# A four-layer graph network on one core: first factor terms moved to ScalarE, x loads of phase two moved to SyncE, page counts read ahead of the page

## The edit

In the first table `fac` gets two buffers, each with its own semaphore for its stores. ScalarE writes the first term of all 16 columns, as copies with a constant scale, at the end of its turn, behind the copy of hT; it raises `begun`, on which VectorE waits before it adds the second terms. In phase two the loads of the old x go from GpSimd's instruction stream to SyncE's, to the head of the turn, ahead of the wait for the new x and its store. In `Visits.page` the count of groups is read before the wait for the page, and a no-op stands behind that wait.

```diff
--- before.py
+++ after.py
@@ -410,8 +410,9 @@
 
         assert depth <= R
 
+        groups = eng.value_load(self.meta[0:1, ds(pg + 1, 1)], min_val=0, max_val=PG // R - 2) + 2
         eng.wait_ge(self.page_loaded, pg * 32 + 32)
-        groups = eng.value_load(self.meta[0:1, ds(pg + 1, 1)], min_val=0, max_val=PG // R - 2) + 2
+        eng.nop(nofuse=True)
 
         def visit(first, off):
             return first + off, off % R, pg * PG + first + off
@@ -607,7 +608,7 @@
         sdh = sb("t_sdh", [P, 2, BATCH, H], BF16)
         sdf = sb("t_sdf", [P, BATCH, H])
         raw = sb("t_raw", [P, 2, FT, 9])
-        fac = sb("t_fac", [P, FT, NSH])
+        fac = sb("t_fac", [P, 2, FT, NSH])
         eft = sb("t_eft", [P, 2, EC, P])
         pT = ps("t_pT", [P, 1024])
         pw = ps("t_pw", [P, 3, 512])
@@ -617,11 +618,11 @@
         xl = [sem("t_xl0"), sem("t_xl1")]
         stored, chain, nchain, fchain = (sem(n) for n in ("t_stored", "t_chain", "t_nchain", "t_fchain"))
         efl, rawl = ([sem(f"t_{n}{r}") for r in range(2)] for n in ("efl", "rawl"))
-        facs = sem("t_facs")
+        facs = [sem("t_facs0"), sem("t_facs1")]
         plan = factor_plan(CG)
         TERMS = max(len(terms) for _, terms in plan)
         ev = {n: Event(sem("t_" + n)) for n in
-              ("varied", "rooted", "ready", "normed", "turned", "copied", "projected", "rowed", "ef_mm", "ef_out", "kept", "parted", "spread", "made")}
+              ("varied", "rooted", "ready", "normed", "turned", "copied", "projected", "rowed", "ef_mm", "ef_out", "kept", "parted", "spread", "made", "begun")}
 
         with nc.Block() as block:
             @block.sync
@@ -637,19 +638,21 @@
                         sp.dma_start(we[16 * t:16 * t + 16, H * t:H * t + H], WeT).then_inc(placed, 16)
                 ev["kept"].start(sp)
 
-                sp.sem_inc(facs, 16)
+                for r in range(2):
+                    sp.sem_inc(facs[r], 16)
                 with sp.Fori(0, STEPS // 2) as half:
                     i = half * 2
                     for r in range(2):
 
                         ev["made"].wait(sp, i + r)
-                        sp.dma_start(shx[:, ds((i + r) * (FT * NSH), FT * NSH)], fac[:].rearrange("p t j -> p (t j)"))\
-                            .then_inc(facs, 16)
+                        sp.dma_start(shx[:, ds((i + r) * (FT * NSH), FT * NSH)], fac[:, r].rearrange("p t j -> p (t j)"))\
+                            .then_inc(facs[r], 16)
                         ev["rowed"].wait(sp, i + r)
                         sp.dma_start(blocks_of(table0, i + r), row[:]).then_inc(stored, 16)
                         sp.wait_ge(stored, (i + r) * 16 + 16)
                         sp.sem_inc(ev["kept"].sem, 1)
-                sp.wait_ge(facs, STEPS * 16 + 16)
+                for r in range(2):
+                    sp.wait_ge(facs[r], STEPS * 8 + 16)
 
             @block.gpsimd
             def _(pool):
@@ -716,7 +719,7 @@
 
             @block.scalar
             def _(act):
-                for n in ("rooted", "normed", "copied", "ef_out"):
+                for n in ("rooted", "normed", "copied", "ef_out", "begun"):
                     ev[n].start(act)
                 def each(it, r):
                     root_scalar(nc, act, ev, it, 1, mv, s, epsc)
@@ -731,6 +734,12 @@
                     ev["turned"].wait(act, it)
                     ev["projected"].wait(act, it - 1)
                     nc.scalar.activation(hT[:], pT[:, 0:BC], ACT.Copy).then_inc(ev["copied"].sem, 1)
+                    act.wait_ge(rawl[r], (it - r) * 8 + 16)
+                    act.wait_ge(facs[r], (it - r) * 8 + 16)
+                    act.nop(nofuse=True)
+                    for col, terms in plan:
+                        ins = nc.scalar.activation(fac[:, r, :, col], raw[:, r, :, terms[0][0]], ACT.Copy, scale=terms[0][1])
+                    ins.then_inc(ev["begun"].sem, 1)
 
                 with in_one_block(nc, act, STEPS // 2) as half:
                     for r in range(2):
@@ -787,17 +796,13 @@
                         parts()
                         assert n.n == 2
 
-                        f = Chain(dve, fchain, it * TERMS)
-                        dve.wait_ge(rawl[r], (it - r) * 8 + 16)
-                        dve.wait_ge(facs, it * 16 + 16)
-
-                        for k in range(TERMS):
+                        ev["begun"].wait(dve, it)
+                        f = Chain(dve, fchain, it * (TERMS - 1))
+                        for k in range(1, TERMS):
                             for col, terms in plan:
-                                if k == 0:
-                                    ins = v.tensor_scalar(fac[:, :, col], raw[:, r, :, terms[0][0]], terms[0][1], None, ALU.mult)
-                                elif k < len(terms):
-                                    ins = v.scalar_tensor_tensor(out=fac[:, :, col], in0=raw[:, r, :, terms[k][0]], scalar=terms[k][1],
-                                                                 in1=fac[:, :, col], op0=ALU.mult, op1=ALU.add)
+                                if k < len(terms):
+                                    ins = v.scalar_tensor_tensor(out=fac[:, r, :, col], in0=raw[:, r, :, terms[k][0]], scalar=terms[k][1],
+                                                                 in1=fac[:, r, :, col], op0=ALU.mult, op1=ALU.add)
                             f(ins)
                         dve.sem_inc(ev["made"].sem, 1)
                     else:
@@ -1591,6 +1596,9 @@
                 def turn(now, last):
                     if now:
                         it, r = now
+                        if layer == 1:
+                            ev["xnew_"].wait(sp, it - 2)
+                            sp.dma_start(xin[:, r], blocks_of(xold, it)).then_inc(xl[r], 16)
                         ev["xnew_"].wait(sp, it)
                         sp.dma_start(blocks_of(xnew, it), xout[:, r]).then_inc(xstored[r], 16)
                     if last:
@@ -1645,11 +1653,6 @@
                     ev["hnew"].start(pool)
 
                     def turn(now, last):
-                        if now:
-                            it, r = now
-                            ev["xnew_"].wait(pool, it - 2)
-                            pool.nop(nofuse=True)
-                            pool.dma_start(xin[:, r], blocks_of(xold, it)).then_inc(xl[r], 16)
                         if last:
                             lt, lr = last
                             ev["ready"].wait(pool, lt)
```

## The program it belongs to

```python
h = jnp.maximum(_layernorm(x), 0.0)
x = x + _L0_gnn_ref(h, edge_index, edge_attr_16, ...)   # attention over the edges
h = jnp.maximum(_layernorm(x), 0.0)
x = x + _L1_gnn_ref(h, edge_index, edge_weight1, ...)   # weighted sum, gelu, gelu(h @ W.T + b)
h = jnp.maximum(_layernorm(x), 0.0)
x = x + _L2_gnn_ref(h, edge_attr_9, edge_index, ...)    # tensor product with 9 harmonics per edge
h = jnp.maximum(_layernorm(x), 0.0)
x = x + _L3_gnn_ref(h, ...)                             # mean of neighbours, two projections, batch norm
...
# inside _L2_gnn_ref: the harmonics of an edge are combined with constants CG
tmp = jnp.einsum('eui,ej,ijk->euk', x1[i1], x2[i2][:, 0, :], CG[p])
```

## The kernel as it stood

| | before |
|---|---|
| median of 3 runs | 9380.15 us (9370.28 to 9380.42) |
| profiled execution | 9408.54 us, span 9406.9 us |
| TensorE busy | 5214.3 us (55%) |
| VectorE busy | 5519.2 us (59%) |
| ScalarE busy | 2415.8 us (26%) |
| GpSimd busy | 6668.1 us (71%) |
| granted TensorE clock, mean | 0.734 of full speed |

### One profiled run, no edit

The page is one execution under the profiler, slowest core; times in us unless marked ns, Lnnn a source line. Parts: engine busy times, 40 slices in busy tenths (PEclk is TensorE's granted clock), DMA queues, the critical chain, the costliest instruction groups (busy, mean ns, idle before and its releaser), DMA issues. The chain is left out here.

```text
span 9406.9 us, 147577 instructions
## 1 busy us (share of the span) xinstructions
PE 5214.3 (55%) x37721; PEld 4633.7 (49%) x38033; DVE 5519.2 (59%) x16969; ACT 2415.8 (26%) x8210; POOL 6668.1 (71%) x6860
## 2 busy tenths in 40 slices
PE   5677777777523333333337777777773333333334
PEld 5566666666423333333336777777773333333333
DVE  6899999999842222222258888888884222222223
ACT  2566666666510000000023333333331000000001
POOL 2677777777457777777757777777774777777774
PEclk7899999999755555555558888888885665665666
DMA  5222222222222222222242222222224222222223
GB/s 197 61 52 52 52 52 52 52 52 52 66 76 52 52 53 52 52 52 52 52 105 59 58 59 59 59 59 59 58 54 108 53 53 53 53 53 53 53 53 106
DMA packets 485161, 587.52 MB, mean 62 GB/s; under 512 B 234979, under 2 KB 363559, under 8 KB 485069
## 3 DMA queue, kind: packets, MB, share of 16 engines
q0 software_dynamic: 227104, 500.09, 20.8%
q1 hardware_dynamic: 257742, 86.41, 3.7%
q10 hardware_dynamic: 224, 0.10, 0.0%
HBM read 520.64 MB, written 65.45 MB: 62 GB/s over the span
## 5 line engine op out<-in xcount | busy, mean ns | idle before, releaser
L485 POOL DMA_INDIRECT s_rows<-table,s_slots x3328 | 3182.2, 956 | 1079.4 <-issue 1002.4
L1347 PE MATMUL s_pagg<-s_hot,s_rows 128*128 128x128 f32 x6656 | 1544.6, 426 | 2712.6 <-DMA s_rows<-table,s_slots 2712.6
L1347 PEld LDWEIGHTS s_pagg<-s_hot,s_rows 128*128 128x128 f32 x6656 | 1438.4, 328 | 2818.8 <-issue 2818.8
L485 POOL DMA_INDIRECT a_rows<-table,a_slots x1664 | 1643.4, 988 | 577.8 <-issue 493.0
L485 POOL DMA_INDIRECT p_rows<-table,p_slots x1664 | 1603.2, 963 | 520.3 <-issue 506.9
L1331 DVE TENSOR_TENSOR sums<-sums,s_pagg 128x128 f32 x416 | 120.2, 289 | 2832.5 <-PE s_pagg L1347 2832.5
L1516 PE MATMUL p_pagg<-p_hot,p_prod 128*128 128x128 f32 (+1 forms) x9984 | 1457.0, 318 | 563.5 <-issue 507.9
L1516 PEld LDWEIGHTS p_pagg<-p_hot,p_prod 128*128 128x128 f32 (+1 forms) x9984 | 1422.1, 221 | 598.4 <-issue 598.4
L1116 DVE TENSOR_REDUCE a_tmax<-a_pz 128x4 f32<-128x512 f32 x1664 | 1134.7, 686 | 16.5 <-PE a_pz L922 6.7
L922 PE MATMUL a_pz<-a_partsT,a_pick 96*128 96x128 bf16 x6656 | 664.2, 223 | 129.4 <-DVE a_tmax L1116 73.7
L1424 ACT ACTIVATE p_prod<-p_rows,p_fac 128x128 f32<-128x128 f32 x1664 | 508.8, 388 | 632.2 <-DMA p_rows<-table,p_slots 632.2
(11 more groups left out here) (267 smaller groups left out, 7399.3 us busy)
## 6 DMA issues: line engine op xcount, KB each, us to landing
s_rows<-table,s_slots POOLq DMA_INDIRECT x3328
a_rows<-table,a_slots POOLq DMA_INDIRECT x1664
p_rows<-table,p_slots POOLq DMA_INDIRECT x1664
x<-n_xout SPq DMA_DIRECT2D x42, 448.0 KB
table<-n_hout SPq DMA_DIRECT2D x42, 448.0 KB
t_eft<-in_ef POOLq DMA_DIRECT2D x14, 960.0 KB
shx<-t_fac SPq DMA_DIRECT2D x14, 960.0 KB, 6.2
p_fac<-shx SPq DMA_DIRECT2D x208, 64.0 KB
```

What stands on the lines that cost most here:

```text
L485: g.indirect_dma_start(rows[:, r, t, 0:width], None, table, bass.IndirectOffsetOnAxis(slots[:, r * G + t:r * G + t + 1], 0)).then_inc(land ...
L1347: ins = pe.matmul(pagg[:, q, 0:P], rows[:, r, t, :], hot[:, q, t, :], start=(t == 0), stop=(t == G - 1))
```

## Measured

Slower: a run takes 0.9% more time than it did.

The changed kernel takes 9459.57 us (median of 4 runs, 9455.84 to 9477.15) against 9376.59 us for the kernel before in the same set of runs. The ratio is 1.009, with a 95% interval of 1.0079 to 1.0102, so 74 to 96 us were lost: 0.9%, small but clear of the spread of the runs. The profiled execution of before lies 32 us above the median of its kernel and that of after 18 us above its own, so the two spans (9406.9 and 9475.5 us) differ by less than the medians do; what follows is therefore read phase by phase.

A forecast was written before the change was run, and what follows sets the result against it. The prediction took the first table to be bound by a ring through VectorE, ScalarE and TensorE, not an engine. It summed 9380 + 67 (first table) + 55 (phase two) - 5 (page count) to about 9497 us, range 9450 to 9540.

The forecast's parts named there:

- a ring: First table: VectorE, ScalarE and TensorE, walked once per turn of seven node blocks, are the bound; about 12.8 us per turn.
- the three pieces of the turn: First table: 10.47 us, sixteen ScalarE copies of 4.9 us and 2.25 us stand end to end; fourteen turns cost +67 us.
- phase two would be slower: Phase two: SyncE issues each load only after the previous turn's stores land; turn 8.3 to 12.5 us, +55 us.
- the early page count: Page count, read a few times in all: no row prices it; some 5 us of gain allowed.
- nothing downstream absorbs the loss: Between phases: barriers stand there, so the rest is not absorbed; 9380 + 67 + 55 - 5, about 9497 us.
- The outcome on the other side: First table and phase two: copies fit ScalarE's idle time, loads stay hidden, VectorE sheds 41 us; 9335 us; faster 0.02.

## Looking back

### Why the direction held, and where one term was mis-sized

The main cause of the outcome is a new wait in a ring. In the first table VectorE, ScalarE and TensorE hand each turn on to one another, and the change put sixteen copies between ScalarE's last step and VectorE's next turn. VectorE now stands idle 139.8 us until these copies are done, and the turn grew from 12.8 to 17.7 us, 68 us over the phase. With the first terms put back on VectorE and everything else kept, the turn was 12.7 us, the phase took 200 us (203 before the change, 271 after it), and the kernel took 9390.1 us instead of 9459.6. With the same copies left on ScalarE, but VectorE's second terms moved one turn later (and the load of the edge features issued ahead of the wait that moved with them), VectorE and ScalarE were as busy as in the changed kernel (94 and 140 us), the phase fell to 211 us, and the kernel took 9400.7 us. So the order costs about 60 of the 68 us. Of the other 8, about 4 arise in the turns: from the first hT copy to the last, 168.4 us pass in that kernel and 164.6 in the kernel before. Between 4 and 5 arise behind the last turn, from the last hT copy to the next phase's page load, 17.7 against 13.1 us: the last copies stand there, and the last factors are stored at 262.1 instead of 250.0.

Point by point:

- That the three pieces of the turn (from VectorE's statistics to ScalarE's copy of hT, then the factor copies, then the tail up to the next statistics) would stand end to end at 10.47 + 4.9 + 2.25 = 17.6 us held: 17.7 measured. The copies were priced by another ScalarE operation of nearly the same size, at 0.306 us each; sixteen took 5.0 us. That this price fitted so well is in part luck. The operation that it was taken from (388 ns in the mean) reads its scale from memory and moves adjacent elements, while the copies (408 ns) have a constant scale and move strided ones; a plain copy of 128x128 into PSUM in the tensor product, in runs of sixteen adjacent elements, took 286 ns. The tail was 2.7 us in one turn of the changed kernel and 2.2 in the turn before it.
- That phase two would be slower because SyncE's load stands behind the landing of the stores held, but the term was mis-sized: +55 us were put on it and +23 measured. The turn was priced at 6 (store) + 5 (load) + 1.1 + 0.4 = 12.5 us and is 10.1. The step that failed was to take landing times from loads that had run together with two stores, 4.6 to 6.4 us. In the changed order a load no longer meets the stores: it lands in 3.8 us, and the whole stretch from the store's issue to the load's issue is 4.8 us. With the loads issued ahead of the waits, on the same queue but beside the stores again, the landing went up to 5.0 us, the turn down to 8.6 us (8.3 before the change), and 21 us came back. So the company of the stores accounts for 1.2 of the 2.2 us between the 6.0 us that a load took in the median before and the 3.8 us after; whether the rest comes from the move from GpSimd's queue to SyncE's, or from the 1.5 us by which the store was ahead, was not separated.
- That the early page count is worth some 5 us held roughly: SyncE's first load of slots comes 0.6 to 0.95 us sooner in each of four phases, about 3 us. No run tried it alone.
- That nothing downstream absorbs the loss held, by the barriers: +68 + 23 - 3 = +88 us by the traces, inside the 74 to 96 us of the timed runs. The 9497 us forecast lies 37 us above the 9460 measured, of which phase two's term is 32; the measured time lies near the lower end of the forecast range of 9450 to 9540.
- The outcome on the other side that the forecast weighed, that VectorE sheds 41 us because the copies fit into ScalarE's idle time, is what busy time alone would say. VectorE did shed it (135.3 to 93.9 us), and the phase became 68 us longer.

The Trainium skill's page "Perfetto Trace Analysis", in the section "Identifying the Most-Contended Engine", says that the engine with the highest occupancy is the most contended one and is to be optimised first, where TensorE's headroom is judged by its weight loads, among others, and not by its matmuls. In the first table before the change VectorE (135.3 of 203 us) and TensorE's weight loads (135.2 us) are level at the top of the compute engines by that measure. This case's trace does not bear the rule out there: VectorE was relieved of 41 us, and the phase took 68 us longer. The section behind it, "Optimization Strategy", tells the reader to look for the semaphore that ends an engine's gaps and what updates it; the trace agrees with that, since the 139.8 us of VectorE's new gaps all end with ScalarE's copies.

What stays open: the stretch from the tensor product's page load to that of the last edge phase took 2254 us in the profile of before and 2236 in that of after, as the 1664 gathers took 963 ns in the mean and then 953. The change leaves these gathers as they were. In the profiles of the three experiments the stretch is 2228 to 2230 us and a gather 949 to 950 ns, so the profile of before stands alone, and it was taken of an execution 32 us above its kernel's median. The timed runs speak for such a variation: with these 18 us the sum would be +70 us, outside the interval of 74 to 96, and without them it is +88, inside. No second profile of the kernel before is there to show it.

### What to carry to other kernels

Work moved from a busy engine to an idle one costs time where it comes to stand between two steps of a ring: look for what the next turn waits for, put the moved piece beside the ring (a second buffer alone did not do it; here the consumer had to be taken one turn later as well), and sum the ring, not the busy times. Even beside the ring the move paid nothing here: VectorE was relieved of 41 us, and the phase was still 8 us longer than before. A queue that takes its instructions in order and waits for its own stores delays everything issued behind the wait: issue the next load first. When the change itself takes an overlap away, don't price the transfers with landing times measured under that overlap.

### What the runs showed of the hardware that was not expected

- A copy of 128x120 with a constant scale, reading every ninth and writing every sixteenth element, took ScalarE 408 ns (one started every 0.31 us), while VectorE's multiply with the same strides took 270 ns (one every 0.18 us). The Trainium skill's page "ScalarE: Activation LUTs", in the section "What ACT_TABLE_LOAD costs", gives 186 ns + 0.833 ns per element for an operation with immediate scale and bias. By that page 120 elements would be an estimated 286 ns, so the measurement, 408 ns, is 122 ns above it. For 896 adjacent elements it would be an estimated 932 ns, and the gelu of phase two, 128x896 from SBUF to SBUF, took 933 ns; so SBUF at both ends does not by itself make the difference. That leaves the strides, which no run changed alone.
- The add of phase two, 128x896 with both inputs in SBUF, took 1.09 us in every turn of the changed kernel, but up to 1.97 us before and 1.66 us in the median with the loads ahead of the waits. It was long where it started soon behind GpSimd's second max operation of 2.2 us, and then it always ended 2.01 to 2.04 us behind that operation's start: started 0.05 us behind it (at 4831.80, before) it took 1.97 us, 0.28 us behind it (at 4823.49, before) 1.74, 0.40 us behind it (at 4967.97, loads ahead of the waits) 1.62, and 0.76 us behind it (at 4794.28, first terms back on VectorE) 1.28. Started 1.02 us behind it (at 4873.23, after) it took its 1.09 us. So it was held for an estimated 0.93 us from GpSimd's start (2.02 - 1.09). The other way round, GpSimd's operation took 2.96 us where it started 0.22 us behind an add (at 4848.69, before), and ended 2.09 us after that add did. The Trainium skill's page "SBUF — State Buffer", in the section "Summary: rules for kernel authors", says that a VectorE operation with two SBUF inputs and a GpSimd operation that reads SBUF exclude each other, and that the later one blocks until the first has finished. The trace agrees only in part: GpSimd's operation behind an add had nearly its whole time still to do when the add ended, but an add behind GpSimd's operation waited for less than half of it. Why the hold is shorter that way was not tried.
